# Expert tiles of a mixture layer: activations transposed one step later, down products two steps later, expert numbers read ahead

**Trace summary.** The page is one execution under the profiler, slowest core; times in us unless marked ns, Lnnn a source line. Parts: engine busy times, 40 slices in busy tenths (PEclk is TensorE's granted clock), DMA queues, the critical chain, the costliest instruction groups (busy, mean ns, idle before and its releaser), DMA issues. The chain is left out here.

```text
span 879.9 us, 16190 instructions
## 1 busy us (share of the span) xinstructions
PE 675.9 (77%) x4569; PEld 469.6 (53%) x4569; DVE 536.2 (61%) x1350; ACT 410.4 (47%) x795; POOL 349.3 (40%) x434
## 2 busy tenths in 40 slices
PE   1599999972673476999999899406959799689997
PEld 0232333322342255887888788304637588467775
DVE  4478887987862112666666666258984487764443
ACT  2589999943342132445444544202244445352221
POOL 4566562566777300655555565412120232010000
PEclk9699999965577686999999999756558999789999
DMA  5223545534678713554554453197530000000001
GB/s 192 79 87 101 163 133 162 188 134 141 195 221 245 210 62 106 155 150 143 154 160 147 145 155 96 47 373 258 198 148 1 0 1 0 0 1 25 23 1 48
DMA packets 98797, 106.69 MB, mean 121 GB/s; under 512 B 33718, under 2 KB 87051, under 8 KB 98081
## 3 DMA queue, kind: packets, MB, share of 16 engines
q1 hardware_dynamic: 85376, 77.82, 30.0%
q0 software_dynamic: 10752, 25.84, 8.0%
q10 hardware_dynamic: 2592, 2.10, 0.7%
HBM read 67.17 MB, written 47.13 MB: 130 GB/s over the span
## 5 line engine op out<-in xcount | busy, mean ns | idle before, releaser
L1201 POOL DMA_INDIRECT yt_dram<-XS,target x128 | 126.0, 984 | 143.0 <-ACT XS L1286 80.8
L451 ACT ACTIVATE probs<-ps 128x1024 f32<-128x1024 f32 x128 | 122.3, 1034 | 6.8 <-PE ps L394 5.8
L761 POOL DMA_INDIRECT xs_dram<-XS,slots x96 | 98.2, 1023 | 39.9 <-issue 28.0
L409 PE MATMUL ps<-probs,vals 128*32 128x256 f32 x1024 | 85.8, 410 | 2.8 <-DVE part L517 2.8
L658 PE MATMUL ps<-big,xh 128*128 x256 | 77.3, 302 | 6.8 <-issue 6.8
L659 PE MATMUL ps<-big,xh 128*128 x256 | 72.9, 285 | 0.0
L660 PE MATMUL ps<-big,xl 128*128 x256 | 71.3, 279 | 0.0
L1057 PE MATMUL ps<-shared_w,xt 128*128 128x384 f32 x64 | 37.3, 724 | 39.2 <-ACT xt L1094 39.2
L1295 DVE TENSOR_TENSOR xl<-ps,xh 128x512 fp32r<-128x512 f32 x64 | 44.3, 692 | 26.4 <-ACT xh L1265 24.9
L658 PEld LDWEIGHTS ps<-big,xh 128*128 128x128 f32 x256 | 49.9, 195 | 14.6 <-issue 14.4
L394 PE MATMUL ps<-q,k 32*128 32x256 f16 x512 | 51.6, 283 | 6.5 <-ACT probs L451 5.2
(11 more groups left out here) (276 smaller groups left out, 1790.1 us busy)
## 6 DMA issues: line engine op xcount, KB each, us to landing
XS<-xs_dram SPq DMA_DIRECT2D x128, 134.5 KB
parts_in<-yt_dram SPq DMA_DIRECT2D x16, 768.0 KB, 5.6
xs_dram<-xs_dram SPq DMA_DIRECT2D x32, 134.5 KB, 3.5
split_dram<-split SPq DMA_DIRECT2D x16, 256.0 KB, 2.4
k<-split_dram SPq DMA_DIRECT2D x64, 64.0 KB, 2.3
q<-split_dram SPq DMA_DIRECT2D x64, 64.0 KB, 2.3
raw<-L_ffn_wg SPq DMA_DIRECT2D x24, 96.0 KB, 2.8
raw<-L_ffn_wu SPq DMA_DIRECT2D x24, 96.0 KB, 3.1
```

Of the source, the lines that this page charges most:

```text
L409: mm = nc.tensor.matmul(mix(r)[32 * j:32 * j + 32, mine // 2, :], vals[:, r4, k, mine, j, :], probs[:, w - k + j // 2, j % 2, k, :], start ...
L451: nc.scalar.activation(probs[:, w, :, :, :], scores(w % 2), ACT.Exp, scale=ALPHA).then_inc(exped, 1)
L761: nc.gpsimd.indirect_dma_start(out=c.xs_dram, out_offset=bass.IndirectOffsetOnAxis(ap=slots[:, t, j:j + 1], axis=0), in_=c.XS[:, t, :], in ...
L1201: nc.gpsimd.indirect_dma_start(out=c.yt_dram, out_offset=bass.IndirectOffsetOnAxis(ap=target[:, s // 2 % META, s % 2 * 2 + n:s % 2 * 2 + n ...
```

**Timings so far.**

- measured time, median of 3 runs: 882.17 us (880.61 to 899.86)
- profiled execution: its time: 881.58 us
- profiled execution: its span: 879.9 us
- TensorE matmul busy over the span: 675.9 us (77%)
- VectorE, ScalarE, GpSimd busy over the span: 61%, 47%, 40%
- tile stage: first row transpose to last scatter: 338.0 to 563.4 us
- TensorE busy from 430 to 460 us: 27.40 of 30 us
- VectorE, ScalarE, GpSimd busy from 430 to 460 us: 18.15, 14.77, 17.72 us
- granted TensorE clock from 370 to 550 us: 1.00
- DMA share from 430 to 460 us: 0.51

**Task.**

```python
scores = jax.nn.sigmoid(x @ gate_w)
topk_w, topk_i = jax.lax.top_k(scores, TOP_K)            # 6 of 32
topk_w = topk_w / (jnp.sum(topk_w, axis=-1, keepdims=True) + 1e-20)
combine = jnp.sum(jax.nn.one_hot(topk_i, N_EXP, dtype=topk_w.dtype) * topk_w[..., None], axis=1)
g = jnp.einsum('td,edf->tef', x, wg)                     # 256 -> 96
u = jnp.einsum('td,edf->tef', x, wu)
act = jax.nn.silu(g) * u
routed = jnp.einsum('tef,efd,te->td', act, wd, combine)  # 96 -> 256
```

**Modification.** The activation transposes of a tile pair move from its gate and up step to the next one, and the down products from one step after gate and up to two steps after. In each of TensorE's steps the order is now gate and up of s, activation transposes of s-1, the expert numbers of s+1 (when s+1 is even), row transposes of s+2, down of s-2. The scaling of a result stands first in the step after its down products, ahead of silu on ScalarE and ahead of everything on VectorE. The buffers and the arithmetic are the same.

```diff
-            def gate_up(s):
+            def experts_of(s):
                 if s % 2 == 0:
                     word = pe.value_load(c.expert_words[0:1, s // 2:s // 2 + 1], min_val=0, max_val=(1 << 24) - 1)
                     four = [pe.snap((word >> (6 * n)) & 63).with_bounds(max_val=EXPERTS - 1) for n in range(4)]
                     of_step[s], of_step[s + 1] = four[0:2], four[2:4]
+
+            def gate_up(s):
                 pe.wait_ge(xl_ready, s + 1)
                 if s >= 2:
                     pe.wait_ge(gated_ready, s - 1)
...
-            staggered([(2, PAIRS, gate_up), (3, PAIRS, down), (2, PAIRS, turn_act), (0, PAIRS, turn_x)])
+            staggered([(2, PAIRS, gate_up), (3, PAIRS, turn_act), (1, PAIRS, experts_of), (0, PAIRS, turn_x), (4, PAIRS, down)])
...
-            staggered([(2, PAIRS, curve), (3, PAIRS, keep_even), (2, PAIRS, act_high), (0, PAIRS, high)])
+            staggered([(5, PAIRS, keep_even), (2, PAIRS, curve), (3, PAIRS, act_high), (0, PAIRS, high)])
...
-            staggered([(1, PAIRS, find), (2, PAIRS, multiply), (3, PAIRS, keep_odd), (2, PAIRS, act_low), (0, PAIRS, low)])
+            staggered([(5, PAIRS, keep_odd), (1, PAIRS, find), (2, PAIRS, multiply), (3, PAIRS, act_low), (0, PAIRS, low)])
```

**After the run.** The kernel now needs 3.9% less time.

The changed kernel takes 847.14 us as the median of five runs (846.9 to 865.74), against 882.17 us before: a ratio of 0.9611, with a 95% interval of 0.9587 to 0.9635. One execution of each kernel was slower than the others, 865.74 us in the changed one at a granted clock of 0.83 against 0.86, and the ratio leaves these two out.

What follows compares the result with a forecast made beforehand. The prediction took TensorE to bound the tile stage at 3.37 us a step, with 37 us of pauses over 64 steps. Less 6 us for pipeline filling, draining and residue, the gain was 31 us: 851 us, between 843 and 863.

Steps and rivals of the forecast that it cites:

- TensorE is the bound, and its pauses are all that can be won: Tile stage: TensorE takes 3.37 us a step at full clock, so only its two pauses, 0.59 us a step, can go.
- The wait for silu and product vanishes: Activation transposes, every step: waiting for the same step's silu and product, 21.4 us idle over 59 steps, should vanish.
- Both shifts are needed: TensorE's order: a whole step of other products before the transposes and another before the down products; no separate size.
- The reading of the expert numbers is mostly hidden, because the queue is ahead: First gate and up product, every second step: most of 13.4 us over 29 steps won, 3 to 5 us left.
- The sum: Tile stage: 37 us of pauses over 64 steps less 6 us of costs gives a gain of 31 us.
- a deeper pipeline: Ends of the tile stage: filling and draining more pipeline steps costs 1 to 2 us.
- The named way to a time that isn't lower: Scaling waits for the scatter of three steps ago; landing in 7 us would make 3.5 us a step, about 888 us.

**Why the prediction was right, and which of its terms were off.**

**The main cause.** TensorE bounds the tile stage, and a step in the middle of it became 0.55 us shorter, 3.36 to 2.81 us. Without any pause a step takes 2.69 us. In every second step TensorE also reads a word with four expert numbers into registers; that is called a reading below. The two shifts took away the wait of every step: the input of the activation transposes is now made a step ahead, while the down products keep their step behind them, and steps in which no expert numbers are read went from 3.17 to 2.69 us. With the shifts alone the steps with a reading stayed long, 3.56 to 3.45 us, and the kernel took 863.0 us, 18 us under the kernel before (881.1 us in those runs). Scaling the results first in the next step brought these steps to 2.77 us and the kernel to 845.5 us, 17.5 us less. With the shifts alone ScalarE stood before a scaling and cast the input of the next down products late. These stand ahead of the reading in TensorE's order, so its sequencer, the unit that hands it its instructions, came to the reading late. With the scaling first it comes there earlier. The full change, which also reads the expert numbers ahead, took 847.1 to 847.7 us. Taken in this order, half of the gain is the shifts' and half the scaling's. The scaling's new place without the shifts was not run, and neither were the shifts without readings.

**TensorE is the bound, and its pauses are all that can be won: right.** The middle steps were shortened at the full granted clock, and with 31 of the 32 readings left out they all took 2.68 to 2.69 us, while GpSimd, the next engine, needs 2.58 us for its two scatters.

**The wait for silu and product vanishes: right for the change as a whole.** It was 21.4 us of idle weight loads over 59 steps and is in no row afterwards. The prediction gave the gain wholly to the products put in between and said nothing of where the results are scaled. That was a step missing: half the gain hung on it, by way of the reading.

**Both shifts are needed: right.** With the activation transposes one step later but the down products still only one step behind gate and up, these waited about 0.8 us in each step for the cast and the subtraction of the same step's transposes. The kernel took 900.8 us, 20 us more than before the change.

**The reading of the expert numbers is mostly hidden, because the queue is ahead: this step missed.** A reading still cost a step 0.25 us (2.93 against 2.68), after 0.39 (3.56 against 3.17), so about a third of that pause was won and not most of it. With 31 of the 32 readings left out the kernel took 840.3 us, so they cost the changed kernel about 7 us, where 3 to 5 had been put down. Moving the reading ahead contributed nothing: alone, in the kernel before, it gave 881.4 us against 881.1 us, and putting it back into its own step, with all else changed, gave 845.5 us, not slower than 847.7 us. There a reading cost 0.08 us. Four single readings show why it differs. The next product behind each started 0.8 to 1.1 us after the reading did, and the pause was what the sequencer's lead over TensorE's array left of it: 0.5 us in the kernel before and with the two shifts alone (leads of 0.4 to 0.5 us), 0.2 us behind the activation transposes of the changed kernel (0.6 us), 0.1 us behind six down products (1.0 us).

**The sum: right in total because two misses cancelled.** The prediction took 37 us of pauses over the stage (its own rows give 34.8 / 59 x 64 = 38), less 3 to 5 us left at the reading, less 1 to 2 us for a deeper pipeline: 31 us, 851 us. Measured over 64 steps:

- The wait for silu and product cost (3.17 - 2.69) x 64 = 31 us, where its idle row made it 21.4 / 59 x 64 = 23 us. This term was too small by about 8 us.
- The reading cost 0.39 x 32 = 12.5 us before and 0.25 x 32 = 8 us after, so 4.5 us were won, where 13.4 / 29 x 32 = 15 us less 3 to 5, so 10 to 12, had been counted. This term was too large by 5 to 8 us.
- Together the steps gave 31 + 4.5 = 35.5 us. The stage went from 225.4 to 191.4 us, 34.0 us less, so its two ends cost about 1.5 us, as predicted. These 34 us are the whole difference of the two profiled times, 881.58 to 847.66 us.

That the result lies 4 us from the forecast is luck in part. The idle rows undercount the wait, as the kernel before shows:

```profile
454.11 0.42 PE L1244 MATMUL ps<-ident,gated 128*96 128x128 f32 x2
...
456.73 0.28 PE L660 MATMUL ps<-big,al 96*128 x1
457.28 0.42 PE L1244 MATMUL ps<-ident,gated 128*96 128x128 f32 x2 [0.27 <-DVE gated L1302]
```

The last down product starts at 456.73 us and the transposes could follow 0.11 us later. They start after 0.55 us, 0.44 late, but the row says 0.27, since the down product counts as busy for 0.28 us. The row of the weight loads says 0.47 in this place, but 0.36 in the mean of all steps, where the lengths of the steps give 0.48.

**The end of the stage, where GpSimd counts.** Over most of the changed stage GpSimd keeps up. But TensorE's last steps, which have no rows left to transpose and then no gate products, take 2.3 and 1.0 us, and GpSimd needs 1.29 us a scatter, 2.58 us a step. When the last activation transposes start, 8 scatters have still to start, where there were 4 before, and so 9.9 us pass to the start of the last scatter in place of 5.3.

**The named way to a time that isn't lower: ruled out.** It needed scatters that land 7 us after they are issued. At the end of the stage, where two scalings did wait for a landing, that can be read off (timeline of the changed kernel):

```profile
520.43 0.98 POOL L1201 DMA_INDIRECT yt_dram<-XS,target  x1 [0.30 <-issue]
...
522.62 0.84 ACT L1288 ACTIVATE XS<-ps,weight 128x256 f32<-128x256 f32 x2 [1.18 <-DMA yt_dram<-XS,target]
...
523.01 0.98 POOL L1201 DMA_INDIRECT yt_dram<-XS,target  x1 [0.30 <-issue]
...
525.19 0.69 DVE L1317 TENSOR_TENSOR XS<-ps,weight 128x512 f32<-128x512 f32 x1 [3.30 <-DMA yt_dram<-XS,target]
...
530.75 0.98 POOL L1201 DMA_INDIRECT yt_dram<-XS,target  x1 [0.30 <-issue]
```

The scaling at 522.62 us waits for the two scatters of three steps before, of which the second is the one at 520.43 us. It ended at 521.41, 1.2 us before the scaling started. For the scaling at 525.19 us it is the one at 523.01, which ended at 523.99, again 1.2 us before. In the steady steps no scaling waited for a scatter.

**What stays open.** The reading shows more behind the activation transposes than behind the down products, with the inputs of both early. That goes with the sequencer's lead (0.6 us against 1.0 us), but why the lead differs was not found. That the scaling's new place helps only through the reading is read from the lengths of the steps and from single rows, not from a run.

**What to carry to other kernels.**

When a pipeline's stages are spread over more steps, look at every engine's order as well as at the bounding one's: an instruction that waits for the end of the step must stand behind nothing that the next step needs, or be moved to the start of that step, where its input is ready. Count a pause from the length of a step with and without it, not from idle rows. A register load on the engine that bounds is hidden as far as that engine's sequencer is ahead when it comes to it: here a reading cost 0.25 us behind two transposes and 0.08 us behind six products whose inputs were early. So try it behind the longest run of work that waits for nothing. And look at the next engine's floor and at the end of the stage before taking the whole sum.

**What the runs showed of the hardware.**

- The load of one word from SBUF into registers took TensorE's sequencer 0.30 us in the kernel before and 0.43 us in the changed one (medians of 32, up to 0.71), and the arithmetic on it 0.15 us. The next product behind such a reading started 0.8 to 1.1 us after the load began (four places).
- TensorE's sequencer came to a reading 0.6 and 1.0 us ahead of the array where the inputs were early, and 0.4 to 0.5 us ahead where an input had come late or only just in time.
- An indirect scatter of 128 rows of 1 KB let the scaling that waited for it start 1.2 us after its issue on GpSimd ended (two places, at a DMA share of 0.03 from 521 to 531 us).
- GpSimd issued such scatters no closer than 1.28 to 1.29 us, 0.98 us busy and 0.30 us between.
- An idle row of TensorE can understate a pause: a matmul counted as busy for 0.28 us, and the next could start after 0.11 us, so a pause of 0.44 us had 0.27 us in its row.
